# Counting rows of the degree table as steps: ScalarE's Sign in place of VectorE's comparison

**Profile.** The page is one execution under the profiler, slowest core; times in us unless marked ns, Lnnn a source line. Parts: engine busy times, 40 slices in busy tenths (PEclk is TensorE's granted clock), DMA queues, the critical chain, the costliest instruction groups (busy, mean ns, idle before and its releaser), DMA issues. The chain is left out here.

```text
span 1442.5 us, 22202 instructions
## 1 busy us (share of the span) xinstructions
PE 1112.5 (77%) x6096; PEld 714.6 (50%) x6096; DVE 1188.3 (82%) x3369; ACT 706.5 (49%) x1571; POOL 944.8 (65%) x999
## 2 busy tenths in 40 slices
PE   3777777775877748878878888777189889998996
PEld 1444444444665525545545555544065556555653
DVE  4799998997987738888778788786179999999998
ACT  1222222222654524444444444443087777777775
POOL 7777777777777757777777777776264444444440
PEclk9799998997999979999999999999599999999998
DMA  7565655564876657787777778776276666666661
GB/s 163 156 162 159 169 153 156 160 175 112 235 217 190 171 160 216 233 240 231 220 232 228 222 221 238 233 228 181 90 212 201 203 203 203 202 202 201 205 201 57
DMA packets 228094, 275.47 MB, mean 191 GB/s; under 512 B 95551, under 2 KB 168519, under 8 KB 227972
## 3 DMA queue, kind: packets, MB, share of 16 engines
q1 hardware_dynamic: 146602, 113.44, 27.4%
q0 software_dynamic: 38176, 77.02, 23.7%
q10 hardware_dynamic: 43194, 83.59, 15.4%
HBM read 171.09 MB, written 102.82 MB: 190 GB/s over the span
## 5 line engine op out<-in xcount | busy, mean ns | idle before, releaser
L383 POOL DMA_INDIRECT item<-in_x,src_all x392 | 381.1, 972 | 121.9 <-issue 118.7
L757 POOL DMA_INDIRECT item_b<-near,index_b x392 | 370.5, 945 | 129.2 <-issue 111.1
L1000 POOL DMA_INDIRECT item_n<-both,pair_first x196 | 185.6, 947 | 190.2 <-PE pre L1041 143.3
L210 DVE TENSOR_TENSOR_SCAN messages_b<-bars,messages_b 96x512 f32<-96x512 bf16 x98 | 125.8, 1284 | 94.8 <-PE messages_b L794 93.9
L210 DVE TENSOR_TENSOR_SCAN messages<-bars,messages 96x512 f32<-96x512 bf16 x98 | 126.0, 1285 | 69.6 <-issue 45.0
L191 PE MATMUL picked<-high,src_hot 128*128 128x196 bf16 x784 | 166.4, 263 | 10.0 <-DVE unused L199 10.0
L191 PE MATMUL picked<-low,src_hot 128*128 128x196 bf16 x784 | 164.7, 261 | 0.0
L915 ACT ACTIVATE lower_b<-pre_b,bias_low 96x512 f32<-96x512 f32 x98 | 66.7, 681 | 174.4 <-PE pre_b L784 171.3
L440 PE MATMUL hist<-cols_hot,rows_hot 125*128 125x392 bf16 x400 | 106.4, 395 | 58.3 <-DVE cols_hot L530 58.3
L1148 ACT ACTIVATE item_n<-item_n,filled 128x192 f32<-128x192 f32 x392 | 145.0, 442 | 4.2 <-DMA item_n<-both,pair_first 4.2
L1041 PEld LDWEIGHTS pre<-root,c 97*128 97x128 f32 (+1 forms) x784 | 95.8, 192 | 99.0 <-DVE c L1065 97.9
(11 more groups left out here) (139 smaller groups left out, 2190.7 us busy)
## 6 DMA issues: line engine op xcount, KB each, us to landing
both<-rows_b ACTq DMA_DIRECT2D x97, 384.0 KB
src_side<-feat ACTq DMA_DIRECT2D x97, 256.0 KB
feat_b<-src_side SPq DMA_DIRECT2D x97, 256.0 KB, 4.4
near<-rows ACTq DMA_DIRECT2D x97, 192.0 KB
rows_b<-near SPq DMA_DIRECT2D x97, 192.0 KB, 4.2
xs<-in_x SPq DMA_DIRECT2D x97, 192.0 KB, 2.7
out<-result SPq DMA_DIRECT2D x97, 192.0 KB, 2.6
src_row<-src_rows SPq DMA_DIRECT2D x98, 128.0 KB, 3.7
```

What stands on the lines that cost most here:

```text
L210: return nc.vector.tensor_tensor_scan(found, bars[:, bass.ds(g.start, g.width)], found, first, ALU.add, ALU.max)
L383: p.indirect_dma_start(item[g.slot][0:g.parts, u, 0:D], None, x[:, :], bass.IndirectOffsetOnAxis(ap=src_all[0:g.parts, g.index * U + u:g.i ...
L757: nc.gpsimd.indirect_dma_start(item[g.slot][0:g.parts, u, :], None, near[:, :], bass.IndirectOffsetOnAxis(ap=index[g.slot][0:g.parts, u:u ...
L1000: nc.gpsimd.indirect_dma_start(item[g.slot][0:g.parts, 2 * h:2 * h + 2, :].rearrange("p u d -> p (u d)"), None, both[:, :], bass.IndirectO ...
```

**Starting point.**

- median of three: 1446.55 us (1446.38 to 1448.53)
- the profiled execution: 1444.2 us, span 1442.5 us
- busy in the span: VectorE 1188.3, TensorE 1112.5, GpSimd 944.8, ScalarE 706.5 us
- counting of rows: from 51.1 to 328.5 us
- gathers of the first stage: 392, from 5.1 to 505.4 us; 0.944 us median
- GpSimd's four selects: 0.25 us apart, from 16.35 to 17.37 us

**Computes.**

```python
def _egnn_conv(x, src, dst, edge_attr, W_msg, W_edge, W_root, b):
    msg = x[src] @ W_msg + edge_attr @ W_edge
    agg = jax.ops.segment_max(msg, dst, num_segments=x.shape[0])
    agg = jnp.where(jnp.isneginf(agg), 0.0, agg)
    return agg + x @ W_root + b
...
c1 = jax.nn.leaky_relu(_egnn_conv(X, src, dst, edge_attr, W1_msg, W1_edge, W1_root, b1))
c2 = jax.nn.leaky_relu(_egnn_conv(c1, src, dst, edge_attr, W2_msg, W2_edge, W2_root, b2))
...
x = _layernorm(x + c2, axis=-1)
```

**Patch.** The one-hot rows become steps: for each edge ScalarE's Sign of (row code + 0.5 - row number) gives +1 for rows up to the code and -1 above, eight activations a batch, placed after the group's features are stored. `hist` then holds sums of steps. At the end of the count a product with `row_after` shifts the table by one row, the difference of the two is halved, and that is the count. VectorE's eight-row comparison and the eight copies that fed it go; GpSimd makes `row_after` with two more selects; TensorE waits for a batch's eight step rows together.

```diff
-                row_code = sb("row_code", [HP, HT], bf16)
+                row_code = sb("row_code", [HP, HT])
-                iota_rows = sb("iota_rows", [HP, P, HSTEPS], bf16)
-                rows_hot = [sb(f"rows_hot{n}", [HP, P, HSTEPS], bf16) for n in range(2)]
+                iota_row = sb("iota_row", [HP, P], bf16)
+                rows_step = [sb(f"rows_step{n}", [HP, HSTEPS, P], bf16) for n in range(2)]
...
-                            pool.wait_ge(made, 5)
+                            pool.wait_ge(made, 6)
...
+                            p.affine_select(out=row_after[:, :], in_=row_after[:, :], compare_op=ALU.not_equal, fill=1.0,
+                                            base=-1, pattern=[[-1, P]], channel_multiplier=1).then_inc(half_made, 1)
+                            pool.wait_ge(half_made, 1)
+                            p.affine_select(out=row_after[:, :], in_=row_after[:, :], compare_op=ALU.not_equal, fill=-1.0,
+                                            base=1 - P, pattern=[[1, P]], channel_multiplier=P).then_inc(ident_ready, 1)
...
+                        pe.wait_ge(rows_step_ready, b.index + 1)
                         for k in range(HSTEPS):
                             pe.wait_ge(hot_ready, b.index * HSTEPS + k + 1)
-                            last = nc.tensor.matmul(hist[:, :], rows_hot[b.pair][:, :, k], cols_hot[b.pair][:, k, :],
+                            last = nc.tensor.matmul(hist[:, :], rows_step[b.pair][:, k, :], cols_hot[b.pair][:, k, :],
...
+                        pe.wait_ge(copied, 1)
+                        nc.tensor.matmul(hist[:, :], row_after[:, :], counts[:, :, :], start=True, stop=True)\
+                            .then_inc(counts_shifted, 1)
...
-                    chain(v.tensor_copy(row_code[:, :], code_a[:, :]))
+                    chain(v.tensor_scalar(row_code[:, :], code_a[:, :], 0.5, None, ALU.add))
...
-                    for k in range(HSTEPS):
-                        v.tensor_copy(iota_rows[:, :, k], iota[0:HP, 0:P])
+                    v.tensor_copy(iota_row[:, :], iota[0:HP, 0:P]).then_inc(codes_ready, 1)
...
-                        codes = row_code[:, bass.ds(b.index * HSTEPS, HSTEPS)]
-                        v.tensor_tensor(rows_hot[b.pair][:, :, :], iota_rows[:, :, :],
-                                        codes.unsqueeze(1).broadcast_to([HP, P, HSTEPS]), ALU.is_equal)
...
-                        chain(v.tensor_copy(counts[:, :, :], hist[:, :].rearrange("p (g u) -> p g u", u=U)))
+                        v.tensor_copy(counts[:, :, :], hist[:, :].rearrange("p (g u) -> p g u", u=U)).then_inc(copied, 1)
+                        dve.wait_ge(counts_shifted, 1)
+                        flat = counts[:, :, :].rearrange("p g u -> p (g u)")
+                        chain(v.tensor_tensor(flat, flat, hist[:, :], ALU.subtract))
+                        chain(v.tensor_scalar(flat, flat, 0.5, None, ALU.mult))
...
+                    def rows_steps(b):
+
+                        if b.back(2):
+                            act.wait_ge(hot_used, b.index - 1)
+                        for k in range(HSTEPS):
+                            column = b.index * HSTEPS + k
+                            last = s.activation(rows_step[b.pair][:, k, :], iota_row[:, :], ACT.Sign,
+                                                bias=row_code[:, column:column + 1], scale=-1.0)
+                        last.then_inc(rows_step_ready, 1)
+
                     def body(g):
                         features(g)
                         store_features(g)
+                        if g.index in BATCH_AT:
+                            rows_steps(Group(BATCH_AT[g.index]))
...
+                    act.wait_ge(codes_ready, 1)
```

More of the change, by code:

```diff
@@ L245, in build_gnn @@
                 minus_first = sb("minus_first", [P, P])
+                row_after = sb("row_after", [P, P])
                 dst_i = sb("dst_i", [HP, HT], i32)
@@ L279, in build_gnn @@
                 hot_ready, hot_used = sem("hot_ready"), sem("hot_used")
+                codes_ready, rows_step_ready, copied, counts_shifted = (sem("codes_ready"), sem("rows_step_ready"),
+                                                                        sem("copied"), sem("counts_shifted"))
+                half_made = sem("half_made")
                 counted, sums_ready, row_sums = sem("counted"), sem("sums_ready"), sem("row_sums")
@@ L456, in finish_counts @@
                     def finish_counts():
-                        pe.wait_ge(ident_ready, 5)
+                        pe.wait_ge(ident_ready, 6)
                         pe.wait_ge(made, 2)
+                        pe.wait_ge(copied, 1)
+                        nc.tensor.matmul(hist[:, :], row_after[:, :], counts[:, :, :], start=True, stop=True)\
+                            .then_inc(counts_shifted, 1)
                         pe.wait_ge(row_sums, 1)
@@ L497, in _ @@
                     v.memset(ones[:, :], 1.0).then_inc(made, 1)
-                    for tile in (next_row, first_row, minus_first):
+                    for tile in (next_row, first_row, minus_first, row_after):
                         v.memset(tile[:, :], 0.0).then_inc(made, 1)
```

**After the run.** Run time stayed within half a per cent, down by 0.43%.

The kernel after takes 1441.45 us (median of six, 1438.17 to 1442.86), the kernel before 1447.1 us in the same comparison: ratio 0.9957, 95% interval 0.9943 to 0.9971, so 4 to 8 us less.

What follows compares the result with a forecast made beforehand. The prediction took GpSimd's gathers, not VectorE, to set the pace: 1446.55 - 9.2 (hold by the row comparison) + 0.8 (selects) = 1438.2, put at 1439 us for holding by column comparisons; range 1435.5 to 1444.5.

Steps and rivals of the forecast that it cites:

- GpSimd sets the pace, not the busier VectorE: First stage: GpSimd's 392 gathers, 1.25 us a step, 5.0 us per group of four, pace it, though VectorE looks like the limit.
- The 9.2 us of stretch goes: Counting, 50 to 330 us: 217 gathers take 214.08 us, undisturbed 204.9; the row comparison's hold of 9.2 us goes.
- a gather that ends inside the eight column comparisons stays at 0.94: While rows are counted: VectorE's column comparisons do not lengthen a gather, which keeps its undisturbed 0.94 us.
- The forecast allowed 0.8 us for that: Column comparisons may take over a little of the holding, so the sum of 1438.2 us was raised to 1439.
- GpSimd's two more selects cost 0.8 us: On GpSimd's path: two added selects with a wait between, estimated at 0.8 us from four like ones 0.25 us apart.
- ScalarE stays under 5.0 us a group: ScalarE while counting: eight Signs of some 1.6 to 2.4 us, plus 1.4 us busy and stores, stay under 5.0.
- The rival, batch groups of 5.4 us by ScalarE: Signs of 0.31 us, in series with ScalarE's stores and copies, push groups to 5.4 us, kernel to 1453; slower 0.10.
- Some 3 us at the end of the count are not on the path: End of the count: product, difference and halving add some 3 us where GpSimd runs ahead and is not held.

**Why the prediction was right, and where its sum was not.**

The main cause of the outcome: GpSimd's gathers set the length of the first stage, and VectorE's eight-row comparison stretched them. With the comparison gone the stretch (what the gathers between 50 and 330 us, while rows are counted, take beyond 0.944 us each) fell from 9.2 to 4.8 us, the last gather starts 3.9 us earlier (505.4 to 501.5 us) and the kernel takes 1441.45 instead of 1447.1 us. With the comparison put back into the new kernel, its output unused, the stretch was 9.1 us (6.1 of it at the comparison, 2.8 in the column comparisons) and the time 1445.62 us; with the comparison left out of the old kernel and nothing added, 4.6 us and 1442.62 us.

- *GpSimd sets the pace, not the busier VectorE.* Right. GpSimd waited 0.3 us for TensorE in both kernels, while VectorE was 75.04 us busy of 80 before. With the column comparisons left out as well VectorE lost 88 us of work between 50 and 330 us, and the kernel got 5 us shorter, no more. A scan as long as the comparison, put in its place, left 1443.65 us (ratio 0.9971, interval 0.9960 to 0.9981): the load alone does not bring back the old time.
- *The 9.2 us of stretch goes.* This term was mis-sized: 4.4 us of it went. The step that failed is "a gather that ends inside the eight column comparisons stays at 0.94" (with these VectorE makes a batch's one-hot columns). It held in the kernel before, for 51 of 54 such gathers; after, 16 of 81 were stretched, by 4.36 us together. The forecast allowed 0.8 us for that. The traces offer a reason, which no run isolated: the two engines fell out of step. Before, most of VectorE's batches followed each other in 5.16 to 5.26 us, as GpSimd's groups did (three steps of 1.25 us and one of 1.51), and 38 of the 54 gathers ended in the fourth of the eight column comparisons. There VectorE gave way: comparisons that nothing holds begin 0.23 us or less apart, and the next one began after 0.27 us. After, batches follow each other in 4.5 to 4.8 us until VectorE has to wait for rows, a group of undisturbed gathers takes 5.0 us, and gathers end in any of the eight. VectorE gave way to 58 of the 81; the 11 gathers that were stretched by over 0.09 us all ended in the fifth or sixth comparison. With a scan as long in place of the row comparison batches came mostly 5.04 to 5.35 us apart, and 18 gathers were stretched in the sixth comparison. Why one engine gives way in one comparison and the other in the next is not shown.
- *GpSimd's two more selects cost 0.8 us.* 1.0: the one long pause of GpSimd, for the selects, grew from 1.20 to 2.18 us.
- *Not foreseen:* the eight copies at the start had held a gather too. It took 2.08 us before; the longest from 12 to 20 us now takes 1.11 us. In the old kernel without its row comparison, where the copies stay, it took 2.09 us. This about pays for the selects. So the account of the last gather's start is: all stretch from 11.1 to 6.1 us, -5.0; selects +1.0; first gather 0.15 later; sum -3.9 us.
- *ScalarE stays under 5.0 us a group.* Right. Eight Signs take 2.44 us, just over the forecast's 1.6 to 2.4: that was taken from a copy without a bias per row (0.31 us; a Sign takes 0.388). The rival, batch groups of 5.4 us by ScalarE, did not come: where the rows are there, batches follow each other in 4.5 to 4.8 us (5.25 before). The Trainium skill, "ScalarE: Activation LUTs", section "What ACT_TABLE_LOAD costs", gives 280 ns + 0.833 ns an element with a pointer as bias and 93 ns of overlap, by which 128 elements take an estimated 387 ns and eight of them 2.44 us; this trace agrees.
- *Some 3 us at the end of the count are not on the path.* The trace bears it out: from the copy of the table to the row sums the end of the count took 3.36 us instead of 0.57, so 2.8 us more, while GpSimd went on with a gather every 1.25 us; its waits for TensorE stayed at 0.3 us.

The range held the outcome although the sum did not: on GpSimd's path 8.4 us less was forecast (9.2 less 0.8), and the last gather starts 3.9 us earlier.

What stays open: the time fell by 5.65 us (interval 4 to 8), the last gather by 3.9 us. The two profiled executions differ by 1.4 us in span, as what comes behind the start of the last gather took 2.5 us longer in the one of the kernel after; times of one kernel lie over 4 us apart, so the difference of 1.8 us can't be placed.

**What to carry to other kernels.**

Before taking work off the busiest engine, look at which engine never waits: here the one that was busy 65% of the span paced the stage, and the busiest one mattered only through how its operations held that one up. Count the hold by single instructions, against their undisturbed length, and reckon with part of a removed hold coming back (here half): the freed engine meets the next operations that can hold it at other times than before. That these hardly held it in the old trace (3 of 54) doesn't tell what they do once the old hold is gone.

**What the runs showed of the hardware that was not expected.**

- A 125x1024 bf16 comparison of two tensors in SBUF stretched indirect gathers of GpSimd: 41 of 46 before, 22 of 24 when put back. The Trainium skill, "SBUF — State Buffer", section "Who interferes with whom", has such an operation contend with GpSimd's reads and leaves descriptor generation out of it as inferred. The runs here show the gathers stretched; as a gather also reads its row numbers from SBUF (`src_all`), they don't show which part of it is held. A hold did not last as long as the comparison: most stretched gathers ended some 0.33 us before the comparison's 0.67 us were over. With the comparison put back, four gathers were held by 0.37 to 0.50 us that would have ended in the scan ahead of it.
- Column comparisons (125x392, int16 to bf16, some 0.31 us each) held some gathers and gave way to others: 3 of 54 gathers were stretched before, 16 of 81 after, 25 of 97 with a scan in place of the row comparison, 17 of 85 with the row comparison alone taken out of the old kernel. Where the gather of the kernel after that began at 146.64 us was held, the comparison under way at its undisturbed end had begun 0.20 us earlier, and the gather ended 0.12 us after the end of the next one. In 46 of the 54 and 58 of the 81 it was VectorE that gave way: the gather kept its 0.94 us, and the comparison under way ended some 0.08 us behind it, before mostly 0.35 us long in place of 0.31, after up to 0.54 us. The Trainium skill says in the same section that, of GpSimd and a VectorE operation in a 2-port mode, whoever issues first gets the shared ports for the whole instruction. No run here shows whether the column comparisons are in such a mode, and by their starts the trace does not fit the rule: the gather of 146.64 us had begun 0.74 us before the comparison that was under way at its undisturbed end, and was held. What a gather needs at its end is not shown.
